# The output weights' split moved from the late attention scores to the last block's expert products

**Trace summary.** One profiled execution on the slowest core, in us unless ns is written; L12 is line 12 of the kernel. 1 busy time (PEld: TensorE's weight loads), 2 busy tenths in 40 slices (PEclk: granted clock), 3 DMA queues, 4 the chain that ended last, 5 costly groups with the idle time before them and its releaser, 6 DMA issues.

```text
span 342.9 us, 7257 instructions; the slowest of 8 cores (339.8 to 342.9 us)
## 1 busy us (share of the span) xinstructions
PE 296.3 (86%) x1972; PEld 274.1 (80%) x1972; DVE 241.4 (70%) x625; ACT 119.3 (35%) x273; POOL 172.2 (50%) x297
## 2 busy tenths in 40 slices
PE   0795979674867999999999999999999979899993
PEld 0584966564866899999899999999999968679972
DVE  3588494555785777878767957768777858777565
ACT  0367541232242332242042042321323147575441
POOL 3196962268556745755665566445602024453054
PEclk9999898996998999999999999999999989999999
DMA  5992111005000000000000000000000000000001
GB/s 142 295 141 110 46 46 48 0 3 159 10 2 2 0 3 3 0 2 2 2 0 3 0 2 2 3 2 1 2 0 1 2 0 5 0 33 0 33 1 61
DMA packets 5158, 9.97 MB, mean 29 GB/s; under 512 B 768, under 2 KB 2432, under 8 KB 4992
## 3 DMA queue, kind: packets, MB, share of 16 engines
q1 hardware_dynamic: 5120, 9.52, 10.5%
HBM read 8.47 MB, written 1.05 MB: 28 GB/s over the span
## 4 chain that ended last, share of the span: by engine, by line
PE 70%; DVE 10%; issue 7%; POOL 5%; ACT 3%; DMA 2%; SPq 1%; DVEq 0%; POOLq 0%; ACTq 0%
PE b_X L105 31%; PE b_F L105 15%; PE c_S L105 7%; PE c_Y L105 3%; PE c_T L1680 2%; DMA wo_raw<-W 2%; PE a_qp L105 2%; POOL x L1558 2%; PE a_misc L530 1%; PE c_T L105 1%; PE b_F L1307 1%; PE b_F L1287 1%; DVE a_h L342 1%; POOL b_rstd L889 1%; PE a_misc L563 1%
## 5 line engine op out<-in xcount | busy, mean ns | idle before, releaser
L105 PE MATMUL b_X<-w_lo,b_h2T_hi 128*128 128x384 f32 (+1 forms) x256 | 81.7, 319 | 2.3 <-ACT b_acc L1032 1.7
L105 PE MATMUL b_X<-w_hi,b_h2T_lo 128*128 128x384 f32 (+1 forms) x256 | 79.1, 309 | 0.0
L105 PE MATMUL b_X<-w_hi,b_h2T_hi 128*128 128x384 f32 (+1 forms) x256 | 79.0, 309 | 0.0
L1209 DVE SCALAR_TENSOR_TENSOR b_acc<-b_X,b_mask,b_acc 128x384 f32<-128x384 f32 x112 | 58.9, 544 | 18.1 <-PE b_X L105 13.4
L105 PEld LDWEIGHTS b_X<-w_lo,b_h2T_hi 128*128 128x128 f32 x256 | 48.2, 188 | 4.0 <-issue 3.3
L105 PEld LDWEIGHTS b_X<-w_hi,b_h2T_hi 128*128 128x128 f32 x256 | 48.2, 188 | 0.2
L105 PEld LDWEIGHTS b_X<-w_hi,b_h2T_lo 128*128 128x128 f32 x256 | 48.1, 188 | 0.0
L887 POOL TENSOR_SCALAR b_ve<-b_mv 128x2 f32<-128x2 f32 x24 | 7.3, 306 | 47.0 <-DVE b_mv L1112 46.3
L1558 POOL TENSOR_TENSOR x<-x,c_term 128x256 f32<-128x256 f32 x24 | 17.7, 736 | 25.8 <-ACT c_term L1598 23.4
L889 POOL TENSOR_TENSOR b_rstd<-b_ve,minus_half 128x2 f32<-128x2 f32 x24 | 18.1, 754 | 3.6
L105 PE MATMUL b_F<-w_lo,b_hid_hi 128*128 128x256 f32 x56 | 16.4, 293 | 3.1 <-DVE b_hid_lo L1132 3.1
(11 more groups left out here) (272 smaller groups left out, 869.5 us busy)
## 6 DMA issues: line engine op xcount, KB each, us to landing
w_raw<-Wkvq SPq DMA_DIRECT2D x8, 384.0 KB, 10.1
x<-x_in SPq DMA_DIRECT2D x8, 256.0 KB, 8.5
wo_raw<-Wo SPq DMA_DIRECT2D x1, 1024.0 KB, 8.5
out<-x SPq DMA_DIRECT2D x4, 256.0 KB, 2.5
wo_raw<-W SPq DMA_DIRECT2D x1, 512.0 KB, 7.1
a_w_raw<-W SPq DMA_DIRECT2D x1, 512.0 KB, 8.9
w_raw<-Wq SPq DMA_DIRECT2D x1, 256.0 KB, 5.7
a_wm<-Wm SPq DMA_DIRECT2D x1, 256.0 KB, 5.9
```

What stands on the lines that cost most here:

```text
L105: last = eng.matmul(out, a, b, start=(begin and i == 0), stop=(end and i == n - 1))
L1209: dve.scalar_tensor_tensor(out=acc[:, b % 2, i, 0:w], in0=X[k % 4][:, 0:w], scalar=mask[:, b % 2, i, e:e + 1], in1=acc[:, b % 2, i, 0:w], ...
```

**Timings so far.**

| what | value |
|---|---|
| time, median of 2 runs | 349.9 us (345.3 and 354.5) |
| profiled execution: its time | 344.39 us |
| its span, slowest core (core 5) | 342.9 us (cores: 339.8 to 342.9) |
| TensorE matmul (PE) busy | 296.3 us, 86% |
| TensorE weight load (PEld) busy | 274.1 us, 80% |
| VectorE (DVE) busy | 241.4 us, 70% |
| GpSimd (POOL) busy | 172.2 us, 50% |
| ScalarE (ACT) busy | 119.3 us, 35% |

**Reference program.**

```python
m = jax.lax.stop_gradient(mask)
q = jnp.einsum('tc,ecd,te->td', x, q_proj, m)
k = jnp.einsum('tc,ecd,te->td', x, k_proj, m)
v = jnp.einsum('tc,ecd,te->td', x, v_proj, m)
scores = jnp.einsum('bqd,bkd->bqk', qh, kh) / jnp.sqrt(D)
scores = jnp.where(causal, scores, jnp.finfo(scores.dtype).min)
attn = jax.nn.softmax(scores, axis=-1)
attn_out = jnp.einsum('bqk,bkd->bqd', attn, vh).reshape(b * t, D)
final = jnp.einsum('td,edc,te->tc', attn_out, o_proj, m * routing_weights)
```

**Modification.** The four `split` steps go out of stage 3. The same work becomes `wo_split:0` to `wo_split:3` in stage 2, done only in the last block (block 7), as the last steps of that block in ACT's and in GpSimd's list. ACT waits there once until the memory under `wo_hi` and `wo_lo` is no longer read by stage 2. The wait for the last expert product goes to the first late exponential.

```diff
 ACT_END = """...
-    attend:7 attend:8"""
+    attend:7 attend:8 wo_split:0 wo_split:1 wo_split:2 wo_split:3"""
 POOL_END = """...
-    x1_norm+2 add_message+2"""
+    x1_norm+2 add_message+2 wo_split:0 wo_split:1 wo_split:2 wo_split:3"""
...
+            def wo_split(b, q):
+
+                if b == BLOCKS - 1:
+                    third = t["third"]
+                    part = third["quarter"](q)
+                    pool.wait_ge(third["wo_high"].sem, third["wo_high"].at(q))
+                    pool.tensor_tensor(third["wo_lo"][:, part], t["wo_raw"][:, part], third["wo_hi"][:, part].bitcast(F32),
+                                       ALU.subtract).then_inc(third["wo_low"].sem, 1)
...
+            def wo_split(b, q):
+
+                if b == BLOCKS - 1:
+                    third = t["third"]
+                    if q == 0:
+
+                        act.wait_ge(t["wo_in"], 16)
+                        act.wait_ge(mask_ready.sem, mask_ready.at(b))
+                        act.wait_ge(rn_steps.sem, rn_steps.at(b))
+                        act.wait_ge(expert_done.sem, expert_done.at(b, 1))
+                    part = third["quarter"](q)
+                    act.activation(third["wo_hi"][:, part], t["wo_raw"][:, part], ACT.Copy).then_inc(third["wo_high"].sem, 1)
...
-ATTEND = """score:0 split:0 turn:0:0 score:1 score:2 turn:0:1 split:1 turn:0:2 exp:0 value:0:0 score:3 split:2 turn:0:3
-    exp:1 turn:0:4 sums:0 score:4 exp:2 value:0:1 value:0:2 turn:0:5 value:0:3 turn:0:6 score:5 split:3 turn:0:7
+ATTEND = """score:0 turn:0:0 score:1 score:2 turn:0:1 turn:0:2 exp:0 value:0:0 score:3 turn:0:3
+    exp:1 turn:0:4 sums:0 score:4 exp:2 value:0:1 value:0:2 turn:0:5 value:0:3 turn:0:6 score:5 turn:0:7
...
         def scalar(act):
-            def split(q):
-                part = quarter(q)
-                if q == 0:
-
-                    act.wait_ge(second["expert_done"].sem, second["expert_done"].at(LAST))
-                act.wait_ge(t["wo_in"], 16)
-                act.activation(wo_hi[:, part], wo_raw[:, part], ACT.Copy).then_inc(wo_high.sem, 1)
-
             def exp(k):
                 s, ch, w, lead, _ = chunk(k)
+                if k == 0:
+
+                    act.wait_ge(second["expert_done"].sem, second["expert_done"].at(LAST))
```

More of the change, by code:

```diff
@@ L962, in gpsimd @@
                  message_norm=message_norm, add_message=add_message, x1_normal=x1_normal, x1_norm=x1_norm,
-                 routing=routing, v_low=v_low)
+                 routing=routing, v_low=v_low, wo_split=wo_split)
             run(0, POOL_START, steps)
@@ L1044, in scalar @@
                  normalise_x1=normalise_x1, h2_high=h2_high, gate_copy=gate_copy, gate_exp=gate_exp,
-                 begin=begin, v_high=v_high, qk_high=qk_high)
+                 begin=begin, v_high=v_high, qk_high=qk_high, wo_split=wo_split)
             run(0, ACT_START, steps)
@@ L1518, in quarter @@
             return slice(q * E * C // 4, (q + 1) * E * C // 4)
+        t["third"] = dict(wo_hi=wo_hi, wo_lo=wo_lo, wo_high=wo_high, wo_low=wo_low, quarter=quarter)
         def run(steps):
@@ L1544, in weights @@
                                    rsum[:, 1, slots].unsqueeze(2).to_broadcast([P, TILES, E]), ALU.mult).then_inc(weight_ready.sem, 1)
-            def split(q):
-                part = quarter(q)
-                pool.wait_ge(wo_high.sem, wo_high.at(q))
-                pool.tensor_tensor(wo_lo[:, part], wo_raw[:, part], wo_hi[:, part].bitcast(F32), ALU.subtract).then_inc(wo_low.sem, 1)
             def out(p, r):
@@ L1558, in out @@
                         pool.tensor_tensor(acc, acc, term[:, p % 2, n, :], ALU.add).then_inc(added.sem, 1)
-            run(dict(split=split, sums=weights, out=out))
+            run(dict(sums=weights, out=out))
         def scalar(act):
-            def split(q):
-                part = quarter(q)
-                if q == 0:
-                    act.wait_ge(second["expert_done"].sem, second["expert_done"].at(LAST))
-                act.wait_ge(t["wo_in"], 16)
-                act.activation(wo_hi[:, part], wo_raw[:, part], ACT.Copy).then_inc(wo_high.sem, 1)
             def exp(k):
                 s, ch, w, lead, _ = chunk(k)
+                if k == 0:
+                    act.wait_ge(second["expert_done"].sem, second["expert_done"].at(LAST))
                 if lead:
@@ L1599, in out @@
                                        scale=weight[:, s, 2 * g + e:2 * g + e + 1]).then_inc(scaled.sem, 1)
-            run(dict(split=split, exp=exp, turn=turn, keep=keep, out=out))
+            run(dict(exp=exp, turn=turn, keep=keep, out=out))
         def vector(dve):
```

**Predicted.** No engine is full at the hand-over; ACT's copy of the keys leads the path to the first late score. Delay +1.1, give-back -0.3 to -0.5, perhaps halved delay: about +0.6 us, forecast 346.5 us, range 343.8 to 353.5.

**Effect.** The edit cost 0.51% of the run time.

The changed kernel takes 346.3 us (median of 13 runs, 345.87 to 348.08), the kernel before 345.2 us (median of 12 runs, the two of the table above among them). The ratio is 1.0051 with a 95% interval of 1.0033 to 1.0069: a small slowdown, clear of noise, of 1.8 us (1.1 to 2.4 us, that is 345.2 x 0.0033 and 345.2 x 0.0069).

A forecast was written before the change was run, and what follows sets the result against it.

The forecast's parts named there:

- ACT held until the copies are done, keys 1.1 us late: At the hand-over to the late scores, four copies hold ACT until at most 279.5, delaying kT_hi and first late score: +1.1 us.
- Part of the delay falls into a stretch at clock 0.68, so it may cost only half: At the hand-over, some of the delay falls where the granted clock is 0.68, so it may cost only half.
- strongest way to a clearly slower kernel: TensorE's longer pause stretches the low clock by 5 us (+1.6 us), value corrections come 1 us late: 349 us; slower chance 0.03.
- 0.3 to 0.5 us given back by the copy that stood ahead of an exponential: In the late scores, removing the copy at 285.21, ahead of an exponential TensorE waited 0.34 us on, gives -0.3 to -0.5 us.
- GpSimd's subtractions off the path: GpSimd's four subtractions (1.28 us each) and the value corrections end at some 283.8, before the first values product at 284.65.
- The sum, +0.6 us and not to be seen: Whole kernel: delay less give-back, perhaps partly halved, +0.2 to +0.8 us, about +0.6 us; chance of staying within 2% 0.95.

**Why the prediction of no change was wrong.**

**The main cause.** The changed kernel is slower (1.0051) because ACT makes the four copies of Wo just ahead of its copies of block 7's keys and queries, for which TensorE stands waiting. This delays the first late score by 1.06 us, and TensorE's longer wait ahead of it, 2.69 instead of 1.63 us, goes with 6.8 us at 1.2 GHz in six of eight cores where seven of eight had 3.4 us before. With the copies put behind the keys and queries the kernel took as long as before (ratio 0.9997, 0.9973 to 1.0020). With the copies left in place and TensorE given extra products in the pause, whose results nobody reads, no core of the profiled run fell to 1.2 GHz there and the ratio was 1.0003 (0.9978 to 1.0028).

- **ACT held until the copies are done, keys 1.1 us late: right.** TensorE's wait for qT_lo, the low part of the queries, went from 1.63 to 2.69 us, 1.06 us more. Two copies instead of four made it 0.02 to 0.03 us late, so the idle 0.90 us ahead of the keys swallows nearly two of them.
- **"Part of the delay falls into a stretch at clock 0.68, so it may cost only half": this step failed.** It took the time at 1.2 GHz (the spell) as fixed, so that a delay could hide in it. In six of eight cores the spell grew with the pause instead, by 3.4 us. Where TensorE was kept at work in the pause, in the changed kernel or in the one before, no core had a spell. The prediction named a longer spell, at +1.6 us, only as its strongest way to a clearly slower kernel and left it out of the sum; it was what happened in six of eight cores of the profiled run. From the last transpose of block 7's queries to the late score that waits 1.29 us for an exponential (the stretch) the changed kernel then needs 18.2 us against 16.3 us. Of these 1.9 us, 1.06 are the delay and 0.9 the longer spell: one of 6.8 us costs 18.19 - 15.73 = 2.46 us against the core without any, one of 3.4 us cost 16.26 - 14.67 = 1.59 us (medians of the cores).
- **0.3 to 0.5 us given back by the copy that stood ahead of an exponential: too much.** With the copies out of the scores and behind the keys the stretch fell by about 0.2 us in cores with a spell and by nothing in a core without one. At full clock TensorE waits there about 0.5 us for VectorE's low part of the transposed exponentials, with the copies among the scores (0.51 us) and without them (0.50 us).
- **GpSimd's subtractions off the path: right.** The first product of the values started 3.3 us after the corrections it needs, and with the subtractions back among the late scores and only the copies moved the ratio was 1.0058.
- **The sum, +0.6 us and not to be seen: too small by a factor of three.** The ratio makes it 1.8 us (1.1 to 2.4). Nor does the sum follow from its terms: 1.1 less 0.3 to 0.5 is +0.6 to +0.8, and with the 1.1 halved it is +0.05 to +0.25, so the stated +0.6 has the delay in full, a give-back that was too large, and nothing for the longer spell. That the predicted 346.5 us lies beside the measured 346.3 us is luck: 346.5 less 0.6 is 345.9 us, a start for which the prediction gives no reason; from 345.2 us the same sum gives 345.8 us.

The Trainium skill (TensorE: Matmul & The Clock Gate, "Part 1: The HAM clock gate (the "warmup" mystery)") says that the clock follows how busy the array has been of late. By that, the traces agree: the extra products, which compute nothing of use, removed the spell in all eight cores of the changed kernel and all eight of the one before.

With the pause's effect on the clock as a term of its own, at the price of the spell that was there already (1.6 us), the sum would have been up to 1.1 + 1.6 = 2.7 us: more than the 1.8 us measured, but a slowdown that can be seen.

What stays open: the changed kernel with extra products has a mean stretch of 15.74 us against 16.05 us for the kernel before, yet their times are equal (1.0003, 0.9978 to 1.0028). The interval holds a gain of 0.3 us, and the mean span of all cores did fall, from 341.5 to 341.3 us; but the time is that of the slowest core, and the cores reach the hand-over up to 4.5 us apart (274.58 to 279.11 us in the trace with extra products). Open is also why the same pause has the longer spell in some cores, the shorter one in others and none in a few.

**What to carry to other kernels.**

Before work is moved in front of a hand-over between stages, read how long its engine idles just before the instruction that the hand-over waits for: here ACT idled 0.90 us before it copied the keys, room for not quite two copies of 0.52 us each, and four were put in. Idle time of the engine as a whole (35% busy, and 5.67 us idle in the same block) says nothing of that; the same four copies cost nothing three exponentials earlier or four copies later. Where a delay lengthens a pause of TensorE, count the clock behind it as a cost of its own and not as a place where the delay hides. The spell can be worth more than the step that was moved: five extra products in the pause of the kernel before took its mean stretch from 16.05 to 14.68 us, and the one execution of it that can be compared took 342.70 us against 344.84 us; whether the whole kernel gains as much was not measured.

**What the runs showed of the hardware.**

- The spells at 1.2 GHz at this hand-over came in two lengths only: 3.4 us or 6.8 us, or not at all, in the 64 core traces of the eight kernels (eight cores each). Where TensorE waited 2.68 or 2.69 us for the low part of the queries, 11 of 16 cores had the long one, 3 the short one and 2 none; where it waited 1.62 to 1.66 us, 1 of 32 had the long one, 29 the short one and 2 none; with extra products in the wait, 0 of 16 had any. In all of them another wait of about 0.81 us and three transposes stand ahead of this one.
- The spell behind a pause may start only when TensorE resumes: in the kernel before, core 5, the 3 us from 279 to 282 us have a mean clock of 0.63 of 2.4 GHz, that is 3.00 x 0.37 / 0.5 = 2.2 us at the lower level, from about 279.8 us on, and the first late score starts at 279.77 us.
- Four copies of 512 elements on ACT take 2.19 us in a row, 0.52 us from start to start, where one alone takes 0.62 us; and GpSimd's four subtractions in a row, 4.96 to 5.04 us, did not lengthen VectorE's sum of 384 columns beside them (0.61 us with and without).
